# A perceiver layer on one core: output maps, a scale and small products placed elsewhere in the program

### Which function is being tuned?

```python
x = layer_norm(image_embeds, ln1_g, ln1_b)            # context, (16, 1601, 128)
l = layer_norm(latents, ln2_g, ln2_b)                 # (16, 64, 128)
q = l @ Wq
k, v = split(concatenate([x, l], axis=1) @ Wkv)       # 16 heads of 64
w = softmax(einsum('bhqd,bhkd->bhqk', q * scale, k * scale))
out = einsum('bhqk,bhkd->bhqd', w, v)                 # -> (16, 64, 1024)
x = x_in + out @ Wo
# second part
lam = exp(sum(lq1 * lk1, -1)) - exp(sum(lq2 * lk2, -1)) + 0.8
attn = softmax(A1) - lam * softmax(A2)
```

### Which lines change?

Six moves; no operation is added or dropped.

- VectorE: the low half of the second block of queries comes ahead of the merge of two maxima of the value weights, not behind it.
- GpSimd: the low half of the latents (`lk[1]`) also waits for the scale `wscale`.
- TensorE: output map pairs 1, 2, 3 follow maximum 5, 8, 11, not 7, 10, 13.
- The small products for lambda (VectorE), their exponential (ScalarE) and the difference (VectorE) move from tiles 4, 6 and 8 of the first slot to tiles 0, 1 and 0/2 of the last slot.

```diff
@@ VectorE, slot
-                    if b.off == 0 and u == 4:
+                    if b is LAST and u == 0:
                         small_weights_lambda(dve, link)
-                    if b.off == 0 and u == 8:
+                    if b is LAST and u == 2:
                         lambdas_vector(dve, link)
@@ VectorE, prologue
             link(amax_values(1))
+            queries_low(Turn(0), 1)
             nc.vector.tensor_tensor(amax[:, 0:1], amax[:, 0:1], amax[:, 1:2], ALU.max).then_inc(amax_rdy.sem, 1)
-            queries_low(Turn(0), 1)
             first_maxima(1)
@@ GpSimd, prologue
             pool.wait_ge(lk_hi_done.sem, 1)
+            pool.wait_ge(wscale_rdy.sem, 1)
             nc.gpsimd.tensor_tensor(lk[1][:], lx[:], lk[0][:], ALU.subtract).then_inc(lk_done.sem, 1)
@@ ScalarE, slot
-                    if b.off == 0 and u == 6:
+                    if b is LAST and u == 1:
                         lambdas_scalar(act)
@@ TensorE, prologue
             for n in range(5, 2 * 8):
                 first_maxima(n)
-                if n in (7, 10, 13):
-                    output_maps((n - 4) // 3)
+                if n in (5, 8, 11):
+                    output_maps(n // 3)
```

### Where does the old version spend its time?

One profiled execution on the slowest core, in us unless ns is written; L12 is line 12 of the kernel. 1 busy time (PEld: TensorE's weight loads), 2 busy tenths in 40 slices (PEclk: granted clock), 3 DMA queues, 4 the chain that ended last, 5 costly groups with the idle time before them and its releaser, 6 DMA issues.

```text
span 955.3 us, 20495 instructions
## 1 busy us (share of the span) xinstructions
PE 914.2 (96%) x8246; PEld 491.1 (51%) x8246; DVE 800.5 (84%) x1591; ACT 701.9 (73%) x1003; POOL 378.7 (40%) x378
## 2 busy tenths in 40 slices
PE   8679999999999999999999999999999999999977
PEld 5444444545454545454545454545454545567653
DVE  5979797979798989898989898989897876498986
ACT  4756878787878787878787878787878677664633
POOL 6472034343434343434343434343434231354443
PEclk9889999999999999999999999999999999999987
DMA  6403030303030303030303030303020200000000
GB/s 213 83 1 71 1 93 2 93 2 75 22 74 21 74 22 73 22 73 22 73 23 72 23 72 24 73 23 72 23 60 23 38 23 24 1 24 24 2 2 22
DMA packets 74565, 41.95 MB, mean 44 GB/s; under 512 B 62276, under 2 KB 69864, under 8 KB 74472
## 3 DMA queue, kind: packets, MB, share of 16 engines
q1 hardware_dynamic: 74184, 39.60, 16.9%
q10 hardware_dynamic: 288, 1.05, 0.3%
HBM read 25.98 MB, written 0.59 MB: 28 GB/s over the span
## 4 chain that ended last, share of the span: by engine, by line
PE 81%; DVE 13%; ACT 3%; issue 2%; DMA 1%; POOL 0%; DVEq 0%; ACTq 0%
PE S L2141 10%; PE S L2132 9%; PE OA L2165 9%; PE OA L2168 9%; PE OA L2171 9%; PE S L2135 9%; PE WW L2075 8%; PE S L1217 2%; PE WW L2102 1%; PE WW L2103 1%; PE WW L2104 1%; DVE amx L802 1%; PE WW L2062 1%; PE WW L2063 1%; PE WW L2064 1%
## 5 line engine op out<-in xcount | busy, mean ns | idle before, releaser
L1849 ACT ACTIVATE region<-S,sigma 128x1024 f16<-128x1024 f32 x208 | 231.8, 1114 | 137.7 <-PE S L2141 137.7
L1530 DVE TENSOR_TENSOR region<-S,region 128x1024 f16<-128x1024 f32 x208 | 252.3, 1213 | 44.2 <-ACT S L1853 44.1
L1518 DVE TENSOR_REDUCE mx<-WW 128x1 f32<-128x512 f32 (+1 forms) x480 | 262.4, 583 | 29.7 <-PE WW L2075 22.4
L1853 ACT ACTIVATE S<-S,sigma 128x1024 f32<-128x1024 f32 x208 | 224.5, 1079 | 0.0
L1662 POOL TENSOR_TENSOR xk<-raw,xk 128x508 f16<-128x508 f32 x64 | 63.3, 999 | 168.1 <-DVE xk L1397 168.1
L2075 PE MATMUL WW<-xT,region 128*128 128x512 f16 x360 | 124.8, 381 | 4.4 <-DVE region L1509 2.1
L2132 PE MATMUL S<-region,xT 128*128 128x512 f16 (+1 forms) x416 | 124.5, 380 | 2.4 <-DVE region L1530 1.7
L2165 PE MATMUL OA<-region,xk 128*128 128x512 f16 (+1 forms) x416 | 123.8, 379 | 0.0
L2135 PE MATMUL S<-region,xT 128*128 128x512 f16 (+1 forms) x416 | 123.7, 379 | 0.0
L2141 PE MATMUL S<-region,xT 128*128 128x512 f16 (+1 forms) x416 | 123.7, 379 | 0.0
L2168 PE MATMUL OA<-region,xk 128*128 128x512 f16 (+1 forms) x416 | 123.7, 379 | 0.0
(11 more groups left out here) (314 smaller groups left out, 1836.6 us busy)
## 6 DMA issues: line engine op xcount, KB each, us to landing
raw<-ctx SPq DMA_DIRECT2D x16, 768.0 KB
rb<-inv_dram SPq DMA_DIRECT2D x16, 512.0 KB, 3.7
xT<-xk SPq DMA_TRANSPOSE x48, 3.1
left_row<-left_pT SPq DMA_DIRECT2D x48, 2.0 KB
raw<-ctx SPq DMA_DIRECT2D x16, 32.5 KB
WO_lo<-L_xattn_Wq ACTq DMA_DIRECT2D x1, 512.0 KB, 3.8
WO_hi<-L_xattn_Wkv ACTq DMA_DIRECT2D x1, 512.0 KB, 4.7
lx<-x SPq DMA_DIRECT2D x1, 512.0 KB, 7.1
```

What stands on the lines that cost most here:

```text
L1518: nc.vector.tensor_reduce(mx[:, r, c:c + 1], W[BANK[("m", n)]][:, 0:width], AX.X, ALU.max)\
L1530: nc.vector.tensor_tensor(p_lo[k], src, p_hi[k], ALU.subtract).then_inc(lo_done.sem, 1)
L1849: nc.scalar.activation(p_hi[k], src, ACT.Exp, scale=sigma[:, 0:1])
L1853: nc.scalar.activation(src, src, ACT.Exp, scale=sigma[:, 0:1]).then_inc(e_done.sem, 1)
```

### What were the times without the change?

| what | us |
|---|---|
| median of 3 runs | 954.18 |
| lowest, highest | 952.11, 957.75 |
| the profiled execution: its own time | 957.0 |
| the profiled execution: span | 955.3 |
| TensorE busy in the span | 914.2 (96%) |
| VectorE busy | 800.5 (84%) |
| ScalarE busy | 701.9 (73%) |
| GpSimd busy | 378.7 (40%) |

### What was expected?

VectorE was taken to pace the prologue, with TensorE busy nearly throughout the first and last slots. Gains of 2.4 + 1.5 + 0.6 = 4.5 us gave 949.7 us, range 946.5 to 953.2.

### Faster or slower?

The kernel needs nearly the same time, 0.36% less.

| | before | changed |
|---|---|---|
| median, 22 runs each | 956.96 us | 952.62 us |
| lowest, highest | 951.53, 959.46 | 948.44, 958.34 |
| ratio, 95% interval | | 0.9964, 0.9948 to 0.998 |
| span of the profiled execution | 955.3 | 952.1 |
| mean granted clock there | 0.983 | 0.983 |

The interval leaves out 1: the change gains 3.4 us, with 1.9 to 5.0 us inside the interval. The times of one kernel spread by 8 to 10 us, three times the gain, so the places are better read from the traces.

The account below looks back on a forecast made before the run.

Parts of the forecast that it names:

- largest term: Prologue, VectorE: one-column merge, 2.10 us beside GpSimd's subtraction, shrinks to about 0.2 us once the low latents wait; 1.9 us gained.
- within half a per cent: Whole kernel: time within 0.5% of before, chance 0.51; faster by more than 0.5% had 0.44, slower 0.05.
- a price put at nothing: Last slot, ScalarE: exponential starts some 2.5 us later, but slack since tile 2 waited 1.31 us for TensorE; nothing charged.
- a lead on VectorE is passed on whole: Prologue: scale, later maxima and statistics come 1.9 us sooner; queries ahead of the merge of maxima add some 0.5; sum 2.4.
- The second term: Prologue, TensorE: pair 1's output maps, 2.01 us on the chain, leave it beside VectorE's statistics behind maximum 5; 1.5 us gained.
- The third term: First slot: ScalarE's 1.35 us wait for the small products goes, TensorE feels part, 0.6 us gained; last slot charged nothing.
- The way to the other side: Last slot's late exponential costs TensorE 2.5 us whole, and a longer low clock in the prologue cancels gains: about 956.5 us.

### Why was the prediction right in direction and wrong in its largest term?

The prediction was 949.7 us against 954.18, that is -4.5 us, with the best chance on "within half a per cent". Measured over 22 runs each: -3.4 us (ratio 0.9964, 0.9948 to 0.998), a small but clear gain. Against two traces of the kernel before (scores of the first slot begin at 65.16 and 64.55 us, mean 64.86) the trace of the changed kernel accounts for -2.0 us in the prologue (62.90), -1.3 us in the first slot and +1.1 us in the last: -2.2 us, inside the interval. That the total came near has luck in it, since the largest term of the sum was there in only one of the two traces of the kernel before, and a price put at nothing was 1.1 us.

- **Main cause.** Two moves gain in the traces. The first is TensorE's output maps in another order among the row maxima of the scores. The stretch from the fifth of these 16 maxima to their merge took 13.82 to 14.28 us in five traces with the old order (mean 14.12) and 12.80 to 13.12 in four of five with the new one (mean 13.02); from the merge to the first scores it took 1.49 us in all five old and 1.38 in all five new. That makes about 1.2 us. The second is the first slot freed of the small products: 50.50 us in place of 51.82 in every trace. The exponential behind these products takes back 1.09 of the 1.32 us in the last slot, so about 1.4 us of the gain are shown. The rest, about 1 us of the 2.0 in the prologue, lies ahead of the fifth maximum and is not shown to come from the change: that maximum began at 48.40 us in the changed kernel and at 49.85 and 48.94 us in the kernel before, but also at 48.44 us in a kernel whose code up to there is that of the kernel before. The times alone prove neither move: with the maps' order alone the ratio was 0.999 (0.997 to 1.0009), and with all of the change but that order 0.9966, so this rests on the traces.

- **The failed step: "a merge of one column took 2.10 us ... should shrink to about 0.2 us", and everything behind it comes 1.9 us sooner.** This merge is the second step of the scale, a product of two single columns. The mechanism is real: VectorE's operation was held until GpSimd's 2.12 us subtraction ended. But it is not there in every execution. In a second trace of the same kernel the merge took 0.16 us, as it did without GpSimd's wait in three more (the change without it, the maps' order alone, the queries' move alone). In the trace with the hold GpSimd's subtraction began 0.04 us ahead of the merge, in the second trace 0.35 us behind it. It follows a cast of ScalarE, which began at 40.17 us in the one and at 41.10 in the other, where ScalarE had waited 1.64 us for TensorE and not 1.07, and TensorE's granted clock was at its lower level there from 39.6 to 43.0 us. In the three other traces without GpSimd's wait the cast began at 40.80 to 40.88 us, with a low stretch at the same place. With GpSimd's wait alone the ratio was 0.9985 (0.9962 to 1.0007). In how many executions of before the hold occurs isn't known.

- **The step after it: a lead on VectorE is passed on whole.** It was not. Moving the low half of the queries ahead of the merge of the value weights' maxima did what it was to do, as this merge took 0.15 to 0.58 us in the six traces with the move and 0.88 to 1.17 in the four without. With that move alone the scale was done 0.64 us sooner (estimate 0.5), but the fifth maximum began 0.19 us sooner, since the first step that combines the statistics took 1.10 us beside a GpSimd product of 1.15 us. In the trace with the real hold the scale came 1.38 us later than in the one without, the fifth maximum 0.91 us and the first scores only 0.61 us.

- **The second term, 1.5 us for the output maps, was of the right size (about 1.2 us in the traces), for a reason half right.** The first moved pair did leave the chain. The prediction said that the pair behind it may become the slow one, and it did: 2.01 us at the low clock. The gain is that two pairs lie on the chain in place of three. Where the low clock lasted to 60 us, as in one trace, the stretch took 14.73 us and the gain was gone.

- **The third term was mis-sized.** Freeing the first slot of the small products was put at 0.6 us; it gave 1.32 us. ScalarE had waited 1.35 us there, and TensorE behind it 1.1 us in two waits for VectorE's maxima; these are in all six traces with the products in that slot and in none of the four without. The price in the last slot was put at nothing, and it was 1.09 us. The prediction took a start 2.5 us late and found slack for it. ScalarE in fact waited 3.27 us, and its next exponentials began 3.5 us later behind its copy of the outputs than before (4.44 us in place of 0.90). The two products took 1.40 us in place of 0.48 beside a GpSimd operation of 2.35 us, and TensorE then waited 0.9 us. With the exponential two tiles later the last slot was back at 48.18 us and the ratio 0.9949 (0.9928 to 0.997), the best of all kernels tried, though its interval overlaps with that of the change.

- **The way to the other side** (slower by a late exponential and a longer low clock) had both mechanisms right: the exponential cost 1.1 of the 2.5 us that it named, and in one trace the low clock took the prologue's gain.

What stays open: the difference between 2.2 us in the traces and 3.4 us in the times. It is within the interval, and two things may be in it. The stretch at the end of the kernel takes about 114.5 or 118.5 us with the same code, and how often each kernel meets the long one isn't known. And the traces don't show every kind of execution: of 64 further executions of the kernel before, 12 took 958.6 to 959.5 us at a mean clock of 0.983 and 12 took 953.5 to 954.6 us at 0.989 to 0.991, while the two traced ones took 957.0 us at 0.983 and 952.1 us at 0.988. The changed kernel took 953.9 to 954.4 us at 0.983 and 949.9 to 950.7 us at 0.990 to 0.991.

### What carries over to other kernels?

A hold that rests on two operations starting within 0.1 us of each other may be absent in the next execution, so look at a second trace before it goes into a sum at full price, and look at what the freed engine meets next. When small work is moved to a slot with slack, place the producer and the consumer tiles apart: the products themselves cost nothing that the last slot shows, and the exponential right behind them cost 1.1 us. Work of TensorE that must be done somewhere is worth trying where the engine it feeds is busy with something else, as the second pair of maps beside the statistics. And when two marks are compared, look at how far they already lie apart ahead of the first changed instruction: here that was 0.4 to 0.5 us of 1.6 to 1.7.

### What did the runs show of the hardware?

GpSimd's operations on two SBUF tensors held VectorE's SBUF operations, with one or with two SBUF inputs: a product of 128x1 took 2.10 us in place of 0.16, two products 1.40 in place of 0.48, a TENSOR_SCALAR of 128x13 took 1.09 in place of 0.17. VectorE's reads of PSUM, and the batch statistics (13 took 2.60 us with GpSimd beside them for 1.9 us, and 2.59 with GpSimd beside them for 1.0 us), were not held. The Trainium skill says in "SBUF — State Buffer", under "SBUF: two separate sides", that VectorE and GpSimd share one port pair as an exclusive lock for the whole instruction, taken by VectorE's two-port modes and, against a GpSimd operation that reads SBUF, by operations with two SBUF inputs. By that rule these traces agree, with the numbers above.

The low stretches of TensorE's clock lie elsewhere in each execution. In two traces of one kernel the clock was at its lower level (1.2 of 2.4 GHz) from 45.5 to 55.7 us in the one, and in the other from 39.6 to 43.0 and 49.9 to 56.7, beside a short stretch near 30 us in both. Each came after a time in which TensorE waited for VectorE, but not each such wait was followed by one: in the first trace TensorE waited 1.79 us up to 38.10 us, and the clock stayed at its upper level until 45.5. From 915 us on they differ too (first the trace with the longer end):

```profile
915.00:955.00 40.00, 31.38 (x145) 16.10 (x145) 27.64 (x94) 12.24 (x43) 17.49 (x21) 0.77 0.04 14
```
```profile
915.00:955.00 40.00, 25.87 (x137) 13.48 (x133) 26.06 (x90) 11.43 (x42) 16.53 (x21) 0.85 0.05 14
```

From the last slot's second copy of outputs to the end the first took 118.6 us and the second 114.7 us, with the same code: more than the whole gain of this change. Across the ten traces that stretch was 114.3 to 114.9 us in six and 118.4 to 118.6 us in four, and nothing between.
